# Dense part of the second feed-forward: routing tables in five pieces, the slots' matmuls in tile 6, the down weights loaded from GpSimd, block 0's gathers first

## The chip, the cores and the metric

The kernel runs on one core of one Trainium2 chip. The time is the device time of one execution in microseconds (us). Before the change it was 761.0 us, the median of 3 runs (760.03 to 765.2).

## The reference

Two layers work on x of shape (4, 256, 256): 4 batches of 256 tokens of width 256. Each layer adds attention (16 heads of 16) and a feed-forward with 8 experts, both modulated per batch (adaLN). What the change touches lies in the feed-forward of the second layer. With h the normalized and modulated x:

```python
conf = sigmoid(h @ conf_W.T + conf_b)                # (tokens, 8)
top_bids, sel = top_k(conf * expert_wealth, 2)
routing = softmax(top_bids)
base_g, base_u = h @ base_gate, h @ base_up          # 256 -> 896, the same for all experts
for e in range(8):
    g = base_g + h @ gate_A[e] @ gate_B[e] * 0.25    # rank 64
    u = base_u + h @ up_A[e] @ up_B[e] * 0.25
    z = silu(g) * u
    oe = z @ base_down + z @ down_A[e] @ down_B[e] * 0.25
    out += sum(routing * (sel == e)) * oe            # each token has 2 of the 8 experts
x = x + gb * out
```

## The kernel before

One list of jobs, made by plan(), sets the order of the work. Each engine walks the same list and does its own share of every job (a job without PSUM banks has no share on TensorE), so a job's place in the list is its place on TensorE, VectorE, ScalarE and GpSimd alike, and an engine that waits in one job holds back all its later ones. SyncE (SP) has an order of its own, written out by hand in the function that `block.sync` takes. DMAs of SP are issued in that order; those of GpSimd (POOL) where its jobs stand.

The second feed-forward has two stages. **The dense part** (dense_tiles) computes for all 1024 tokens, in 8 tiles of 128, what does not depend on the expert chosen, and stores it to DRAM:

- xd t: the tile times gate_A and up_A of all experts, 12 matmuls of 512 columns (L1043). ScalarE copies the result to the only buffer `lora_rows_out` (L1305) once the store of tile t-1 has landed; SP stores it (L757, 512 KB).
- bg t and bu t: base gate and base up, 12 matmuls of 448 columns each (L1052). ScalarE copies bg (L1137), VectorE copies bu (L1590), into the two buffers of `base_rows_out` in turn; a copy waits until the store of the copy before the last has landed. SP stores each (L764, 448 KB).

xd, bg and bu take the bank pairs [0,1], [2,3], [4,5] in turn. So in tiles 0 to 5 a group of tile t+1 waits until the same kind of tile t has been copied out. The up groups of tiles 6 and 7 stand behind all others.

Between these groups the list has smaller jobs. The float32 products are made of a rounded part and a rest (three matmuls for one), and the split of the weights is done here: sB e splits the LoRA B weights of expert e (ScalarE L1284 twice, VectorE L1658 twice; SP loads a piece of 448 KB ahead), sA c one of 7 pieces of down_A (ScalarE L1288, GpSimd L1829), sD base_down (ScalarE L1291, GpSimd L1833), sb down_B (ScalarE L1296, VectorE L1665). down_B is loaded (L772) into the buffer of the LoRA B pieces, so after the last sB. Further: op 3, ln 3 and xT 3 finish the attention of batch 3, normalize and transpose it; rt b is the router of batch b (TensorE L997; VectorE L1495 to L1542, which waits twice for a tanh of ScalarE, L1221 and L1223); hs1 b splits the transposed batch (ScalarE L1344, VectorE L1585).

The routing tables sort the 2048 pairs (token, expert) into 23 blocks of 128 slots, each of one expert: oh sums the one-hot picks (VectorE L1597); rk counts ranks by matmuls with `before_me` (TensorE L1060, L1063), and VectorE makes from them each pair's slot, its block, a comparison of the slot with 0 to 127 for each of 16 columns of pairs (L1626), the products with the values to move (L1628), and each block's expert (L1633 to L1637), in one go in job rk; sl is 16 matmuls (L1068) that move token and weight to their slots, and VectorE makes the index tables of the gathers from them (L1641 to L1651).

**The expert blocks** (expert_blocks) then run over the 23 blocks. For block i GpSimd gathers from DRAM the LoRA rows (gather_lora, L1732), the gate and the up rows (gather_base, L1745), and copies the LoRA rows twice side by side (twice, L1740). TensorE transposes them (xt, L1074) and multiplies them with the expert's LoRA B (lb, L1085); VectorE adds the gathered rows (L1679), ScalarE takes silu (L1322), VectorE multiplies (L1689); TensorE transposes the hidden rows (ht, L1093) and multiplies with the down weights (L1103, L1113, L1118); the result is scattered by an adding DMA (L1866). In TensorE's order xt 1 stands before ht 0. The gathers of blocks 0 to 3 (LoRA) and 0 to 2 (base) are issued by GpSimd in job xt 0; those of later blocks once per block in job yb.

## Time and profile before

| | us |
|---|---|
| median of 3 runs | 761.0 |
| the profiled execution | 759.67 |
| its span, first to last instruction | 757.9 |
| TensorE (PE) busy | 681.0 (90% of the span) |
| VectorE (DVE) busy | 524.1 (69%) |
| ScalarE (ACT) busy | 320.5 (42%) |
| GpSimd (POOL) busy | 304.3 (40%) |
| mean granted TensorE clock | 0.966 |

The profile is of one execution. Its rows give busy times of each engine; "[7.54 <-DVE x L1590]" behind a row says that the engine stood idle for 7.54 us before it and what ended that. PEclk is the granted clock of TensorE as a share of its full speed, 2.4 GHz. Times in the rows below are from the start of the span.

### The profile page before, as it was taken

Reading aid. Unit: us, or ns where it says so; the run is one execution under the profiler, and the core shown is the slowest. Engines: PE = TensorE matmul, PEld = TensorE weight load, DVE = VectorE, ACT = ScalarE, POOL = GpSimd, SP = SyncE. Lnnn points to the kernel's source line nnn. Section 1 sums busy time; section 2 is a strip of 40 time slices with the busy share of each in tenths; the row PEclk is TensorE's granted clock in tenths of the full one; section 3 lists DMA queues with packets and bytes.
Section 4 is the critical chain, followed back from the end, with each engine's and each line's share of the span. In section 5 each row is a group of like instructions: output and inputs, shape, how many; then the busy total and the mean of one; then the engine's idle time right before and its main releaser. Section 6 shows DMA issues by size and latency. Waiting matters only on the chain.

```text
span 757.9 us, 13060 instructions
## 1 busy us (share of the span) xinstructions
PE 681.0 (90%) x4732; PEld 585.0 (77%) x4732; DVE 524.1 (69%) x1003; ACT 320.5 (42%) x528; POOL 304.3 (40%) x352
## 2 busy tenths in 40 slices
PE   5959999979999898998999999787936999999993
PEld 2548888968888677877787888676836999999993
DVE  3778797686665775676868578595535777777772
ACT  1333543445544447437273734362731333333330
POOL 5231220015443553435133410001552777777751
PEclk9979999999999999999999999997967999999997
DMA  8452000000000000005200000566653667666652
GB/s 287 131 239 110 1 2 1 1 1 1 1 1 1 1 0 1 1 1 179 86 16 1 16 0 16 191 229 244 231 191 98 175 157 183 152 183 150 184 140 71
DMA packets 23265, 69.66 MB, mean 92 GB/s; under 512 B 3919, under 2 KB 9439, under 8 KB 22675
## 3 DMA queue, kind: packets, MB, share of 16 engines
q1 hardware_dynamic: 14002, 40.18, 15.2%
q0 software_dynamic: 9200, 28.65, 14.5%
q8 instruction: 40, 0.66, 0.4%
q14 instruction: 23, 0.18, 0.1%
HBM read 52.02 MB, written 17.84 MB: 92 GB/s over the span
## 4 chain that ended last, share of the span: by engine, by line
PE 37%; DVE 18%; issue 6%; DMA 3%; ACT 2%; POOL 1%; POOLq 0%; DVEq 0%; SPq 0%; ACTq 0%
PE psum L1085 5%; PE psum L1013 4%; DVE gate_up L1679 4%; DVE hidden L1689 3%; PE psum L1052 3%; PE psum L976 3%; PE psum L1093 2%; PE psum L1030 2%; PE psum L1113 2%; PE psum L903 2%; PE psum L1043 1%; PE psum L912 1%; PE psum L978 1%; PE psum L1074 1%; PE psum L964 1%
## 5 line engine op out<-in xcount | busy, mean ns | idle before, releaser
L1013 PE MATMUL psum<-hT_split,wgu_split 128*128 128x512 f32 x408 | 101.5, 398 | 1.6 <-issue 1.3
L1137 ACT ACTIVATE arena<-psum 96x1024 bf16<-96x1024 bf16 (+5 forms) x96 | 67.8, 739 | 55.7 <-PE psum L903 33.2
L1013 PEld LDWEIGHTS psum<-hT_split,wgu_split 128*128 128x128 f32 x408 | 74.8, 188 | 17.5 <-issue 2.4
L1215 ACT ACTIVATE arena<-psum 128x768 f32<-128x768 f32 x64 | 51.7, 809 | 78.7 <-PE psum L964 78.6
L976 PE MATMUL psum<-arena 128*128 128x256 f32 x256 | 78.6, 389 | 1.6 <-ACT arena L1215 1.6
L1811 POOL TENSOR_TENSOR wgu_split<-expert_weights,wgu_split 128x512 fp32r<-128x512 f32 (+1 forms) x34 | 43.7, 1287 | 89.9 <-ACT wgu_split L1251 89.9
L1113 PE MATMUL psum<-down_split,hidden_split 128*128 128x256 f32 x483 | 72.5, 291 | 0.0
L1475 DVE RECIPROCAL arena<-psum 64x256 f32<-64x256 f32 x32 | 56.3, 1759 | 15.6 <-PE psum L978 15.0
L1454 DVE TENSOR_REDUCE arena<-psum 128x2 f32<-128x512 f32 (+1 forms) x96 | 60.9, 679 | 6.1 <-PE psum L931 5.6
L1113 PEld LDWEIGHTS psum<-down_split,hidden_split 128*128 128x128 f32 x483 | 62.1, 190 | 0.0
L1030 PE MATMUL psum<-wd_split,hidden_split 128*128 128x256 f32 (+1 forms) x408 | 59.6, 296 | 1.0 <-DVE hidden_split L1574 1.0
L1866 POOL DMA_INDIRECT out_sums<-expert_out,block_target x23 | 53.0, 2304 | 17.1 <-DVE expert_out L1715 9.4
L1785 POOL COPY arena<-arena 128x512 bf16<-128x512 bf16 x16 | 9.9, 616 | 114.7 <-DVE arena L1448 114.7
L1030 PEld LDWEIGHTS psum<-wd_split,hidden_split 128*128 128x128 f32 (+1 forms) x408 | 53.1, 191 | 2.7 <-issue 2.0
L961 PE MATMUL psum<-arena 96*128 96x256 bf16 (+1 forms) x256 | 53.7, 248 | 0.0
L978 PEld LDWEIGHTS psum<-arena 128*128 128x128 f32 x256 | 48.6, 190 | 6.6
L964 PE MATMUL psum<-arena 66*128 66x256 bf16 (+1 forms) x256 | 53.6, 247 | 0.0
L978 PE MATMUL psum<-arena 128*128 128x128 f32 x256 | 49.2, 274 | 0.0
L1085 PE MATMUL psum<-lora_b_split,lora_rows_split 128*128 x184 | 45.8, 394 | 2.9 <-DVE lora_rows_split L1670 2.9
L1574 DVE TENSOR_TENSOR hidden_split<-arena,hidden_split 128x512 fp32r<-128x512 f32 (+1 forms) x34 | 26.9, 790 | 27.3 <-ACT hidden_split L1272 27.3
L1052 PE MATMUL psum<-base_high,hT_split 128*128 128x448 f32 x128 | 38.4, 382 | 7.5 <-DVE base_rows_out L1590 7.5
L1322 ACT ACTIVATE gate_up<-gate_up 128x896 f32<-128x896 f32 x23 | 22.0, 956 | 53.8 <-DVE gate_up L1679 53.8
(206 smaller groups left out, 1564.1 us busy)
## 6 DMA issues: line engine op xcount, KB each, us to landing
expert_weights<-in_wgu SPq DMA_DIRECT2D x1, 4224.0 KB, 12.7
lora_rows_dram<-lora_rows_out SPq DMA_DIRECT2D x8, 512.0 KB, 5.3
lora_b<-in_wb SPq DMA_DIRECT2D x8, 448.0 KB, 4.6
gate_rows_dram<-base_rows_out SPq DMA_DIRECT2D x8, 448.0 KB, 4.8
up_rows_dram<-base_rows_out SPq DMA_DIRECT2D x8, 448.0 KB, 2.9
expert_weights<-in_wmod SPq DMA_DIRECT2D x6, 512.0 KB, 7.3
expert_weights<-in_wd SPq DMA_DIRECT2D x1, 2176.0 KB, 18.5
expert_weights<-in_wbase SPq DMA_DIRECT2D x1, 1792.0 KB, 9.2
```

Of the source, the lines that this page charges most:

```text
L961: mm(o, kT[0:NPART * HD, slot(L, b), h * NKV[L] // NH, kc * P:(kc + 1) * P], qT[0:NPART * HD, slot(L, b), h, S - nq:S], start=False, stop= ...
L964: last = mm(o, small["msel"][:, h, :], mT[:, slot(L, b), S - nq:S], start=False, stop=i == 1, skip_group_check=True)
L976: mm(pb[:, 0:S], vpad[:, slot(L, b), 0, h, :], pr[:, pu, at0 + i * S:at0 + (i + 1) * S], start=u % 2 == 0 and i == 0, stop=False)
L978: last = mm(pb[:, P:S], vpad[:, slot(L, b), 1, h, :], pr[:, pu, at1 + i * P:at1 + (i + 1) * P], start=False, stop=u % 2 == 1 and i == 1)
L1013: last = mm(pb, wgs[:, n % 2, w, c, int(kind == "u"), :], hTs[:, d, c, :], start=t == 0, stop=t == len(terms) - 1)
L1030: last = mm(pt[:, banks[t // TB], t % TB * D:(t % TB + 1) * D], h0s[0:rows0(i), n % 2, d, t * P:(t + 1) * P], wd0s[0:rows0(i), n % 2, w, : ...
L1052: last = mm(pt[:, banks[q], 0:IH1], hTs1[b % 2][:, d, c, j * P:(j + 1) * P], wbs1[w][:, c, g, q * IH1:(q + 1) * IH1], start=n == 0, stop=n ...
L1085: last = mm(pt[:, 2 * g + q, 0:IH1], xas[:, d, g, :], wbb[:, :, :, :].rearrange("p e g n -> p (e g n)")[:, bass.ds(expert[i % 2] * (2 * I1 ...
L1113: last = mm(pt[:, 6, 0:D], hks[:, d, c, :], wds[:, w, c, :], start=c == 0 and n == 0, stop=False)
L1137: nc.scalar.activation(dst, src, ACT.Copy).then_inc(done[kind], 1)
L1454: vec.tensor_reduce(mx[:, slot(L, b), j, i * nh:(i + 1) * nh], pb.rearrange("p (h k) -> p h k", h=nh), AX, ALU.max).then_inc(done[kind], 1)
L1475: link(vec.reciprocal(rs[0:P // 2, :], pb[P // 2:P, 0:S]))
```

## The change

In dense_tiles the small jobs stand elsewhere. xT 3 moves from before to after bg 1; rt 3 from after bg 1 to after xd 2; oh from after xd 2 to after bu 2; rk from after bg 2 to after xd 3. VectorE's share of rk ends with the pairs' slots; the rest are new jobs without banks: r2 (after bu 3) the blocks, r3 (after xd 4) the 16 comparisons, r4 (after bu 4) the products, r5 (after xd 5) the blocks' experts. sl moves from after bu 3 to after xd 6. sB 6 stands after bg 6 instead of after xd 6; sb stands behind bu 7 instead of behind bg 7.

The loads of down_A, base_down and down_B leave SP's order. GpSimd issues the first two at the end of its share of op 3, the third in job bg 7, once all LoRA B pieces are split.

In job xt 0 GpSimd issues block 0's three gathers first, each as soon as what it reads is stored, then those of the next blocks.

```diff
--- before.py
+++ after.py
@@ -218,7 +218,7 @@
 
         def beside_dense(todo):
             for kind, *key in todo:
-                job(kind, *key, banks=[] if kind in ("ln", "hs1", "sB", "sA", "sD", "sb", "oh") else None)
+                job(kind, *key, banks=[] if kind in ("ln", "hs1", "sB", "sA", "sD", "oh", "r2", "r3", "r4", "r5") else None)
 
         def tile(t, *then):
             for kind, todo in zip(("xd", "bg", "bu"), then):
@@ -228,15 +228,16 @@
         ring([6, 7])
         L = 1
         tile(0, [("op", L, 3), ("rt", L, 2)], [("sB", 0)], [("ln", L, FFN, 3)])
-        tile(1, [("xT", L, FFN, 3)], [("rt", L, 3), ("sB", 1)], [("hs1", 2)])
-        tile(2, [("oh",)], [("rk",), ("sB", 2)], [("sA", 0)])
-        tile(3, [], [("sB", 3), ("sA", 1)], [("sl",), ("hs1", 3)])
-        tile(4, [("sA", 2)], [("sB", 4), ("sA", 3)], [("sA", 4)])
-        tile(5, [("sA", 5)], [("sB", 5), ("sA", 6)], [("sD",)])
-        tile(6, [("sB", 6)], [])
-        tile(7, [("sB", 7)], [("sb",)])
+        tile(1, [], [("xT", L, FFN, 3), ("sB", 1)], [("hs1", 2)])
+        tile(2, [("rt", L, 3)], [("sB", 2)], [("oh",), ("sA", 0)])
+        tile(3, [("rk",)], [("sB", 3), ("sA", 1)], [("r2",), ("hs1", 3)])
+        tile(4, [("r3",), ("sA", 2)], [("sB", 4), ("sA", 3)], [("r4",), ("sA", 4)])
+        tile(5, [("r5",), ("sA", 5)], [("sB", 5), ("sA", 6)], [("sD",)])
+        tile(6, [("sl",)], [("sB", 6)])
+        tile(7, [("sB", 7)], [])
         job("bu", 6, banks=pair())
         job("bu", 7, banks=pair())
+        job("sb", banks=[])
 
     def expert_blocks():
 
@@ -842,15 +843,9 @@
                 store_base(sp, "bg", t)
                 store_base(sp, "bu", t)
                 load_lora_b(t + 2)
-                if t == 0:
-                    load("wda1", wda1)
-                if t == 2:
-                    load("wd1", wd1)
             for t in (NT - 2, NT - 1):
                 store_lora(sp, t)
                 store_base(sp, "bg", t)
-            sp.wait_ge(wblo_ready, 2 * E)
-            load("wdb1", wdb1)
             for t in (NT - 2, NT - 1):
                 store_base(sp, "bu", t)
             sp.wait_ge(scattered, 16 * NBLK)
@@ -1617,19 +1612,22 @@
                     link(vec.tensor_tensor(pair_pos[:, :, :, :], picks[:, :, :, :],
                                            pick_pos[:, :, :].unsqueeze(2).broadcast_to((P, NT, 2, E)), ALU.mult))
                     link(vec.tensor_reduce(slot_no, pair_pos[:, :, :, :].rearrange("p t k e -> p (t k) e"), AX, ALU.add))
+                elif kind == "r2":
                     link(vec.tensor_tensor(reach[:, :, :], slot_no.unsqueeze(2).broadcast_to((P, 2 * NT, NBLK + 1)),
                                            starts.unsqueeze(1).broadcast_to((P, 2 * NT, NBLK + 1)), ALU.is_ge))
                     vec.tensor_reduce(slot_blk, reach[:, :, :], AX, ALU.add)
                     link(vec.tensor_tensor(pair_blk[:, :, :], reach[:, :, 0:NBLK], reach[:, :, 1:NBLK + 1], ALU.subtract))
                     link(vec.scalar_tensor_tensor(slot_in, slot_blk, -float(P), slot_no, ALU.mult, ALU.add))
+                elif kind == "r3":
                     for n in range(2 * NT):
                         vec.tensor_scalar(pair_slot[:, n, :], slot_iota, slot_in[:, n:n + 1], None, ALU.is_equal)
+                elif kind == "r4":
                     dve.wait_ge(picked_ready, 2)
                     vec.tensor_tensor(pair_val[:, :, :, :],
                                       pair_of.unsqueeze(3).broadcast_to((P, 2 * NT, NVAL, NBLK)),
                                       pair_blk[:, :, :].unsqueeze(2).broadcast_to((P, 2 * NT, NVAL, NBLK)),
                                       ALU.mult).then_inc(pairs_ready, 1)
-
+                elif kind == "r5":
                     link(vec.tensor_tensor(below[:, :, :], first_at.unsqueeze(1).broadcast_to((P, NBLK, E)),
                                            starts[:, 0:NBLK].unsqueeze(2).broadcast_to((P, NBLK, E)), ALU.is_le))
                     link(vec.tensor_reduce(block_ef[:, :], below[:, :, :], AX, ALU.add))
@@ -1801,6 +1799,9 @@
                     inverse_std(key[0])
                 elif kind == "op":
                     inverse_std(step_of(*key[:1], ATT, key[1]) + B)
+                    if key == (1, B - 1):
+                        gp.dma_start(wda1, dram["wda1"]).then_inc(loaded["wda1"], 16)
+                        gp.dma_start(wd1, dram["wd1"]).then_inc(loaded["wd1"], 16)
                 elif kind == "rs":
                     inverse_std(step_of(0, FFN, key[0]) + B)
                 elif kind == "w0":
@@ -1832,24 +1833,31 @@
                     pool.wait_ge(wdhi_ready, 1)
                     gp.tensor_tensor(wds[:, 1, :, :], wd1, wds[:, 0, :, :].bitcast(F32),
                                      ALU.subtract).then_inc(wdlo_ready, 1)
+                elif kind == "bg" and key[0] == NT - 1:
+                    pool.wait_ge(wblo_ready, 2 * E)
+                    gp.dma_start(wdb1, dram["wdb1"]).then_inc(loaded["wdb1"], 16)
                 elif kind == "xt" and key[0] == 0:
 
                     pool.wait_ge(index_ready, 1)
                     pool.wait_ge(xrows_stored, 16 * NT)
-                    for i in range(4):
-                        gather_lora(i)
-                    for i in range(2):
-                        twice(i)
+                    gather_lora(0)
                     for t in range(NT):
                         base_stored(pool, "bg", t)
-                    for i in range(3):
-                        gather_base(i, 0)
+                    gather_base(0, 0)
+                    twice(0)
                     for t in range(NT):
                         base_stored(pool, "bu", t)
                     pool.wait_ge(gates_stored, 16 * B)
                     after_pe(pool, "bu", (NT - 1,))
-                    for i in range(3):
-                        gather_base(i, 1)
+                    gather_base(0, 1)
+                    gather_lora(1)
+                    for i in (1, 2):
+                        for g in range(2):
+                            gather_base(i, g)
+                        if i == 1:
+                            gather_lora(2)
+                            twice(1)
+                    gather_lora(3)
                     twice(2)
                 elif kind == "yb" and key[1] == 2:
                     i = key[0]
```

## Rows read from the trace of the kernel before

**Rows 1.** Busy time by stretch; start:end, length, busy (xinstructions) of each engine, clock, DMA share, GB/s

```profile
core 0: us, PE busy (x) PEld busy (x) DVE busy (x) ACT busy (x) POOL busy (x), PEclk, DMA share, GB/s
480.00:490.00 10.00, 6.91 (x35) 5.85 (x34) 6.12 (x23) 4.76 (x8) 0.67 (x1) 1.00 0.86 276
490.00:500.00 10.00, 10.00 (x53) 8.88 (x51) 6.70 (x27) 4.41 (x8) 0.00 (x0) 1.00 0.95 337
...
510.00:515.00 5.00, 0.00 (x0) 0.00 (x0) 4.83 (x8) 1.57 (x2) 2.05 (x1) 0.61 0.00 0
515.00:520.00 5.00, 4.25 (x11) 3.80 (x12) 2.87 (x3) 0.00 (x0) 0.00 (x0) 0.50 0.72 201
...
600.00:650.00 50.00, 49.38 (x368) 46.19 (x367) 38.73 (x61) 17.53 (x34) 38.81 (x35) 1.00 0.65 163
```

**Rows 2.** Timeline of TensorE; start, busy us, instruction [idle before, what ended it]

```profile
488.63 0.63 PE L893 MATMUL psum<-c_identf,xn 128*128 128x128 f32 x4 [3.09 <-DVE xn L1416]
...
515.75 1.12 PE L1052 MATMUL psum<-base_high,hT_split 128*128 128x448 f32 x2 [7.54 <-DVE base_rows_out L1590]
...
520.40 1.61 PE L1068 MATMUL psum<-x_resid,xn 128*128 128x138 bf16 x16
521.82 0.70 PE L1043 MATMUL psum<-lora_a_high,hT_split 128*128 128x512 f32 x2
...
557.64 0.66 PE L1074 MATMUL psum<-c_identf,lora_rows_twice 128*128 128x128 f32 x2 [5.12 <-POOL lora_rows_twice L1740]
```

**Rows 3.** Timeline of VectorE, the routing tables and what stands behind them

```profile
500.59 0.23 DVE L1605 COPY resid_tmp<-psum 128x72 f32<-128x72 f32 x1
...
504.46 3.62 DVE L1626 TENSOR_SCALAR xn<-c_slots,x_resid 128x128 bf16<-128x128 bf16 x16
508.00 2.45 DVE L1628 TENSOR_TENSOR x_resid<-c_slots,x_resid 128x2208 bf16<-128x2208 bf16 x1
...
511.54 3.16 DVE L1658 TENSOR_TENSOR lora_b_split<-lora_b,lora_b_split 64x896 fp32r<-64x896 f32 x2
```

**Rows 4.** Chain of work that ended last, the handover; start, length, what

```profile
550.44 0.32 SPq L764
550.80 4.01 DMA lora_b<-in_wdb
...
560.60 5.52 DMA up_rows_dram<-base_rows_out
...
567.06 4.93 DMA up_rows<-up_rows_dram,block_token
572.01 1.10 DVE gate_up L1679
```

**Rows 5.** Timeline of ScalarE: second tanh of a router, LoRA copy of tile 2, a split

```profile
494.49 0.21 ACT L1223 ACTIVATE sig<-diff 128x6 f32<-128x6 f32 x1 [1.33 <-DVE diff L1516]
...
499.72 1.03 ACT L1305 ACTIVATE lora_rows_out<-psum 128x1024 f32<-128x1024 f32 x1 [2.55 <-DMA lora_rows_dram<-lora_rows_out]
...
501.62 1.91 ACT L1284 ACTIVATE lora_b_split<-lora_b 64x896 fp32r<-64x896 f32 x2
```

**Rows 6.** Timeline of SP's DMA issues

```profile
479.61 0.82 SPq L769 DMA_DIRECT2D lora_b<-in_wb  x2
...
488.58 0.64 SPq L772 DMA_DIRECT2D arena<-in_wda  x1
489.26 0.85 SPq L757 DMA_DIRECT2D lora_rows_dram<-lora_rows_out  x1
```

**Rows 7.** The page's DMA issues; size of one, median us from issue to landing

```profile
gate_rows_dram<-base_rows_out SPq DMA_DIRECT2D x8, 448.0 KB, 4.8
up_rows_dram<-base_rows_out SPq DMA_DIRECT2D x8, 448.0 KB, 2.9
...
arena<-in_wda SPq DMA_DIRECT2D x1, 1792.0 KB, 9.8
```

**Rows 8.** Timeline of GpSimd: two doublings, a gather's issue

```profile
556.05 2.78 POOL L1740 COPY lora_rows_twice<-lora_rows 128x256 f32<-128x256 f32 x2
...
567.06 0.94 POOL L1745 DMA_INDIRECT up_rows<-up_rows_dram,block_token  x1 [4.59 <-DMA up_rows_dram<-base_rows_out]
```

## The prediction, written before the changed kernel had run

> **What bounds the kernel now.** I read the busy times by stretch first. The expert blocks at the end are full: from 600 to 650 us TensorE is busy 49.38 of 50 us at full clock [rows 1]. The diff touches nothing that TensorE, VectorE or ScalarE does inside a steady block, so the change can only pay in the dense part (about 470 to 552 us) and in the handover to the blocks (552 to 574 us). There the timeline of TensorE shows three holes: 3.09 us before the transpose of batch 3, 7.54 us before the up matmuls of tile 3, and 5.12 us before the first transpose of the blocks [rows 2]. The large hole ends with a copy on VectorE (L1590). VectorE's timeline says why that copy was late: the routing tables start at 500.59 and run, in its program order, up to the LoRA split at 511.54; then comes the split (3.16 us), and only at its end, 514.7, the copy of tile 2's up half [rows 3]. The hole costs twice: the granted clock, 1.00 before, falls to 0.61 and then 0.50 (1.2 of 2.4 GHz) behind it, and stays there through tile 3's up matmuls and the slots' matmuls (515.75 to 521.8) [rows 1, 2].
>
> The chain of waits shows the handover: load of the down LoRA weights (4.01 us), their splits on ScalarE and VectorE, the two last up copies behind those splits, their stores (5.52 us), the gather of block 0's up rows (4.93 us), and at 572.01 the add that needs them [rows 4]. The last dense matmul had ended at 557.64 - 5.12 = 552.5; I call this E. So 19.5 us lie between E and the add.
>
> **Part 1, the order of the dense part.** Three terms bound it: TensorE's own work, the transfers, and the copies that wait in order.
>
> TensorE alone: from 521.82 [rows 2], the start of tile 4, to E=552.5 lie 12 matmul groups with no hole. The same groups follow in the new order, plus the slots' matmuls, which took 1.42 us at half clock (521.82 - 520.40) and so 0.7 us at full clock. The question is when tile 4 starts.
>
> Tile 1: the base gate matmuls now stand ahead of the transpose and cover most of the 3.09 us hole (they need 2.4 us). The transpose would end at about 489.4, the up matmuls at 491.8, tile 2's first group at 494.6.
>
> Then the transfers decide. ScalarE's copy of tile 2's LoRA rows waits for the store of tile 1's, which landed at 499.72 [rows 5]. Up to and with that store, issued at 489.26 [rows 6], SP had queued 5.56 MB since 479.6 (from the tensors' shapes: three LoRA B pieces and three base stores of 0.46, two LoRA stores of 0.52, 0.39 of sums, and 1.83 of down A), and the DMA engines were never idle: 276 and 337 GB/s [rows 1]. Now GpSimd issues down A and the down weights together, right after its work for batch 3 at about 480.7, so 2.75 MB are in flight before most of SP's stores. Bounds: if SP's transfers went as if GpSimd's weren't there, 3.74 MB at 0.33 MB/us from 481.5 (issue at 479.61 [rows 6] and some 2 us to start) land at 493 to 494; if all of GpSimd's go ahead, it is 499.72 plus 0.92 MB / 0.33 = 502.5. I take 502, since down A was already ahead in the old queue and the row is thus the nearest case, minus half a us of issue time that SP saves (0.64 for the load of down A [rows 6]).
>
> The Trainium skill (DMA: Bandwidth & Descriptors, section Queues, rings and completion order) has each DMA engine alternate between the queues that have work, packet by packet. By it GpSimd's loads also slow the earlier stores, and by equal shares the store in question would still land near 502; the sum would be the same within 0.5 us. No transfer of GpSimd overlaps these stores in this trace, so it doesn't show that sharing.
>
> From that landing S the new order is a chain: copy of the LoRA rows 1.03; the router of batch 3, which has moved behind this copy on ScalarE, and needs two tanh there, the second 1.33 us behind the first with VectorE's steps between them [rows 5], some 1.8 in all; the base gate copy 0.9; the LoRA B split 1.9 on ScalarE [rows 5] and 1.1 more on VectorE; the up copy 1.08; the one-hot sum 0.2. At S + 8.1 TensorE can do the rank matmuls (0.3), on which it now waits in order: a new hole. It had ended tile 3's LoRA group at S + 4.8, so the hole is some 3 us. Then base gate and base up of tile 3, 4.9 us. Tile 4 starts at S + 13.3 = 515.3, against 521.82: **6.5 us gained**. If S is 494 or earlier, TensorE has no such wait and its own work ends tile 3 at 508.2: 13.6 us.
>
> The tables in pieces cost no new work, the same instructions stand in five places. VectorE has per tile a split (2.2) and an up copy (1.08); tile 4 adds the 16 comparisons (3.62) and the 2208-wide product (2.4) [rows 3], so 9.3 us against a tile of 7.6. It catches up in tile 5, whose own piece is 1.3 us. By this count the up copy of tile 4 ends about when TensorE wants the banks, and the product some 3 us before the slots' matmuls. I cost the lag at nothing, the cover being the 5 us of LoRA and gate matmuls between two up groups; without it (splits that take 3.16 instead of 2.2, as at 511.54) 1 to 3 us are lost. The slots' matmuls cost 0.7. Down A is wanted by ScalarE at about 507 and lands before that.
>
> **Part 2, the down LoRA weights from GpSimd and their split last.** Their split leaves the up copies' way. Copy 6 runs when its matmuls end. Copy 7 needs the buffer of gate store 7, which was issued at 550.44 = E - 2.1; with 4.8 us to land it is free at E + 2.7, and the copy ends at E + 3.8. The store takes 2.9 (the median of up stores [rows 7]) to 5.52 us [rows 4]; I take the middle, E + 8.1. GpSimd needs 0.94 to start the gather (566.12 to 567.06), and this 4.93 [rows 4]: the add starts at E + 13.9 instead of E + 19.5, **5.6 us gained** (4.3 to 7.6). The other legs are earlier: GpSimd waits for the last split at E - 1.5 to issue the load, by the 4.01 us of the old load [rows 4] it lands near E + 3, and the splits, the block's transposed rows and its LoRA matmuls follow by about E + 10.
>
> **Part 3, block 0's gathers first.** Block 0's up gather no longer has others of its group beside it, which I have not counted as a gain. Behind it stand two LoRA gathers, three base gathers and a doubling, 1.25 us each, before block 1's transposes, which TensorE has ahead of block 0's hidden transposes. The doubling took up to 1.4 us here [rows 8]. That comes to the time when the hidden rows are ready, give or take: I cost it at 0.3 us (0 to 1.5).
>
> **Sum.** 6.5 - 0.7 + 5.6 - 0.3 = 11.1 us. The profiled execution took 759.67 (span 757.9, 1.8 around it), so 748.5 for it; the median of the three runs is 761.0, 1.3 above it, and it is the median I predict: **749.8**.
>
> **The rivals.** *SP's stores are not held up.* GpSimd's loads share the engines but SP's stores land as if alone, S = 494. For: SP's queue is shorter by 2.75 MB. Against: the DMA engines were saturated already. The gain is 13.6 - 0.7 + 5.6 - 0.3 = 18.2 us, 742.8.
>
> *Only the tail pays.* The hole at tile 3 is replaced by others: the wait for the one-hot sum behind the router, and VectorE's lag in tile 4, with the clock falling again. 3 us of idleness left the clock at 1.00 at 488, 7.5 did not [rows 1, 2]. Two holes of 2.5 and 3 us within 15 us are between the two. If it falls, some 5 us of matmuls run at half rate and cost 2.5, and the lag 3 more: 11.1 - 5.5 = 5.6 us, 755.4. If the stage gains nothing, 756.
>
> *Slower: down A late.* ScalarE takes the first down A split in order, right ahead of tile 3's LoRA copy. If the load lands after 507, everything behind it is late by the same amount, and from 518 on (507 plus the 11 us of gain) the kernel is slower. The old load of 1.8 MB took 9.8 us on SP [rows 7]; a plain load of that size on GpSimd isn't in the trace, where GpSimd builds a gather of 128 rows in 0.94 us [rows 8]. At 896 pieces of 2 KB that would be 6.7 us of building, so landing by 500; only four times that delay turns the sign. At 526 it would give 769. The Trainium skill (SBUF — State Buffer, section SBUF: two separate sides) says that GpSimd can't write descriptors while VectorE is in a two-port mode, which speaks for this rival; no plain load of GpSimd in this trace shows it.
>
> **How the numbers follow.** My forecast (gain of 8.5 to 14) 0.52; stores not held up (14 to 19) 0.22; only the tail pays (3 to 8.5) 0.20; slower 0.06. About 1% (7.6 us) can be told from no change. Faster by over that takes the first two and a quarter of the third, 0.79; within it 0.15; slower 0.06. The range reaches from 742 (all of the second case) to 755.5 (most of the third).
>
> **What would show it.** The 7.54 us hole of TensorE before tile 3's up matmuls is gone, with no stretch at 0.50 from 510 to 522. A shorter wait stands before the rank matmuls. The store of tile 1's LoRA rows lands near 502; if it lands near 494, the second case holds. Tile 4 starts near 515. The last up copy ends under 4 us after the last dense matmul, and the add of block 0's up rows starts about 14 us after it. I am wrong if ScalarE is found waiting for down A, or TensorE for the pair tables.

## The result, and the profile after

The changed kernel takes a median of 757.0 us (753.4 to 759.1), the kernel before, run beside it on the same chips, 761.05 us. The ratio is 0.9934, with a 95% interval of 0.9913 to 0.9954: 5.0 us faster (3.5 to 6.6). The forecast was 749.8 us in a range of 742 to 755.5. The kernel became faster, but by less than half of the 11.1 us, and the time lies outside the range. The profiled execution took 756.1 us (759.67 before).

The two traces have to be laid over each other with care. Batch 3's output projection starts at 477.51 us in the new trace and at 475.08 in the old. Nothing before it was changed; over all thirteen traces of this study this start lies between 475.08 and 478.16. So I count from this start in both. Four marks then tell the story: tile 4's first matmul, E (the end of the last dense matmul), the add of block 0's up rows, and the same add of block 1.

```
us from the start of batch 3's     before   forecast    after
output projection
tile 4 starts                       46.7      40.2       37.6
E                                   77.4      71.6       75.0
add of block 0's up rows            96.9      85.5       90.0
from there to block 1's add          8.2       8.5        8.75
```

"Forecast" is the prediction's own times less 475.08. Tile 4 gained 9.1 us in this execution, where 6.5 were forecast (the experiments show how far this mark scatters). From tile 4 to E the old kernel needed 30.7 us, the forecast 31.4, the new kernel 37.4: six us went there. The handover gained 4.5 of the 5.6 us.

TensorE's timeline of the changed kernel (start, busy us, instruction, and in brackets the idle time before it with what ended it) shows the holes:

```profile
477.51 1.97 PE L982 MATMUL psum<-arena 128*128 128x256 f32 x8 [1.21 <-DVE arena L1472]
...
509.88 0.35 PE L1055 MATMUL psum<-resid_tmp,c_slots 128*128 128x64 bf16 x8 [1.71 <-DVE resid_tmp L1592]
...
515.15 0.63 PE L1038 MATMUL psum<-lora_a_high,hT_split 128*128 128x512 f32 x2
...
540.59 1.06 PE L1038 MATMUL psum<-lora_a_high,hT_split 128*128 128x512 f32 x2 [3.44 <-DVE base_rows_out L1585]
...
560.91 0.66 PE L1069 MATMUL psum<-c_identf,lora_rows_twice 128*128 128x128 f32 x2 [8.40 <-POOL lora_rows_twice L1738]
...
570.21 0.66 PE L1069 MATMUL psum<-c_identf,lora_rows_twice 128*128 128x128 f32 x2 [4.27 <-POOL lora_rows_twice L1738]
```

E is 560.91 - 8.40 = 552.51. The 7.54 us hole of [rows 2] is gone, as intended, and the hole before the rank matmuls is only 1.71 us. But tile 7's first matmul (540.59) waits 3.44 us for an up copy on VectorE, and takes 1.06 us where the same form takes 0.63 in tile 4. The busy times by stretch (columns as in [rows 1]) show the clock:

```profile
500.00:505.00 5.00, 5.00 (x19) 4.50 (x18) 4.32 (x19) 2.03 (x5) 0.00 (x0) 0.67 0.72 218
505.00:525.00 20.00, 18.29 (x94) 15.78 (x93) 16.65 (x46) 13.15 (x17) 6.11 (x4) 1.00 0.73 254
525.00:540.00 15.00, 12.04 (x68) 10.04 (x66) 14.77 (x11) 10.21 (x11) 12.23 (x5) 1.00 0.38 129
...
541.00:545.00 4.00, 4.00 (x12) 3.20 (x11) 2.82 (x8) 0.00 (x0) 0.00 (x0) 0.60 0.86 255
```

From 541 to 545 TensorE is busy all the time at a granted clock of 0.60 of 2.4 GHz, 1.6 us of lost work. Hole and clock are 5.0 of the six us. From 525 to 540 VectorE is busy 14.77 of 15 us. Its timeline names the reason:

```profile
530.59 1.45 DVE L1631 TENSOR_TENSOR resid_tmp<-resid_tmp,c_ranks 128x184 f32<-128x184 f32 x1
532.07 0.35 DVE L1633 TENSOR_REDUCE block_expert_f<-resid_tmp 128x23 f32<-128x184 f32 x1
532.45 0.78 DVE L1634 TENSOR_SCALAR block_expert_f<-block_expert_f 128x23 f32<-128x23 f32 x1
533.26 4.04 DVE L1635 CAST block_expert<-block_expert_f 128x23 uint32<-128x23 f32 x1
537.33 2.20 DVE L1656 TENSOR_TENSOR lora_b_split<-lora_b,lora_b_split 64x896 fp32r<-64x896 f32 x2
539.46 1.08 DVE L1585 COPY base_rows_out<-psum 128x896 f32<-128x896 f32 x1
...
567.52 1.09 DVE L1677 TENSOR_TENSOR gate_up<-psum,up_rows 128x896 f32<-128x896 f32 x1 [0.46 <-DMA up_rows<-up_rows_dram,block_token]
```

A cast of 128x23 elements (L1635) took 4.04 us. It stands in the experts' table (job "r5"), which the change put ahead of tile 5's split and up copy. GpSimd's timeline has, at the same time, an instruction of the same length, the subtraction of the down weights' split:

```profile
483.05 1.21 POOL L1803 DMA_DIRECT2D arena<-in_wda  x1
484.27 0.64 POOL L1804 DMA_DIRECT2D arena<-in_wd  x1
...
524.02 9.17 POOL L1830 TENSOR_TENSOR lora_down_a_split<-arena,lora_down_a_split 128x512 fp32r<-128x512 f32 x4 [2.54 <-ACT lora_down_a_split L1283]
533.22 4.04 POOL L1834 TENSOR_TENSOR down_split<-arena,down_split 128x1792 fp32r<-128x1792 f32 x1
...
552.16 1.05 POOL L1730 DMA_INDIRECT lora_rows<-lora_rows_dram,block_lora_row  x1 [0.31 <-issue]
...
562.86 0.97 POOL L1743 DMA_INDIRECT up_rows<-up_rows_dram,block_token  x1 [2.09 <-DMA up_rows_dram<-base_rows_out]
```

The subtraction runs from 533.22 to 537.26, the cast from 533.26 to 537.30. The operations ahead of the cast are slow too, beside GpSimd's shorter subtractions of down_A: L1631 takes 1.45 us and L1634 0.78, where the kernel before, with GpSimd idle, has 0.34 and 0.18. L1634 ends at 533.23, just behind the last of those subtractions (533.19). The late up copy of tile 5 (539.46) has a second effect, on SP's queue, which waits in order (its DMA issues, then ScalarE's copy of tile 7's LoRA rows):

```profile
540.56 0.32 SPq L765 DMA_DIRECT2D up_rows_dram<-base_rows_out  x1
...
541.40 0.64 SPq L758 DMA_DIRECT2D lora_rows_dram<-lora_rows_out  x1
```

```profile
501.02 1.02 ACT L1300 ACTIVATE lora_rows_out<-psum 128x1024 f32<-128x1024 f32 x1 [0.81 <-DMA lora_rows_dram<-lora_rows_out]
...
534.34 1.03 ACT L1300 ACTIVATE lora_rows_out<-psum 128x1024 f32<-128x1024 f32 x1 [1.20 <-DMA lora_rows_dram<-lora_rows_out]
...
546.76 1.03 ACT L1300 ACTIVATE lora_rows_out<-psum 128x1024 f32<-128x1024 f32 x1 [6.85 <-DMA lora_rows_dram<-lora_rows_out]
```

Tile 6's LoRA rows were copied by 535.37, but their store went out at 541.40, behind the store of up half 5. ScalarE, which needs that buffer again, stood idle for 6.85 us, and gate copy 7, with its store, came late. The chain that ended last of the changed kernel answers to [rows 4]:

```profile
550.71 2.49 DMA gate_rows_dram<-base_rows_out
...
553.29 1.10 DVE base_rows_out L1585
...
554.41 7.50 DMA up_rows_dram<-base_rows_out
```

The last up store takes 7.50 us to land here, against 5.52 in [rows 4].

### The profile page after: what moved, and what is told of

It reads as the page before. It is cut to its first block, busy times and chain, and to the rows that moved or that the text cites. A ratio compares the mean times of both kernels' runs of the same rounds, so it can differ in the third digit from the quotient of the medians.

```text
span 754.3 us, 13062 instructions
## 1 busy us (share of the span) xinstructions
PE 685.0 (91%) x4732; PEld 586.8 (78%) x4732; DVE 528.1 (70%) x1003; ACT 320.3 (42%) x528; POOL 309.8 (41%) x355
## 3 DMA queue, kind: packets, MB, share of 16 engines
q1 hardware_dynamic: 12802, 36.90, 13.9%
## 4 chain that ended last, share of the span: by engine, by line
PE 33%; DVE 18%; issue 7%; DMA 4%; ACT 2%; POOL 2%; POOLq 0%; DVEq 0%; SPq 0%; ACTq 0%
PE psum L1080 5%; PE psum L1008 4%; DVE gate_up L1677 3%; DVE hidden L1687 3%; PE psum L971 3%; PE psum L1025 2%; PE psum L1088 2%; PE psum L1108 2%; PE psum L898 2%; DMA gate_rows_dram<-base_rows_out 2%; DVE lora_b_split L1656 1%; PE psum L907 1%; PE psum L973 1%; PE psum L1069 1%; PE psum L959 1%
## 5 line engine op out<-in xcount | busy, mean ns | idle before, releaser
L1874 POOL DMA_INDIRECT out_sums<-expert_out,block_target x23 | 53.2, 2313 | 17.3 <-DVE expert_out L1713 13.8
L973 PEld LDWEIGHTS psum<-arena 128*128 128x128 f32 x256 | 49.0, 192 | 6.9
L1569 DVE TENSOR_TENSOR hidden_split<-arena,hidden_split 128x512 fp32r<-128x512 f32 (+1 forms) x34 | 26.9, 790 | 27.3 <-ACT hidden_split L1267 27.3
L971 PEld LDWEIGHTS psum<-arena 128*128 128x128 f32 x256 | 39.6, 193 | 3.6 <-ACT arena L1210 2.0
## 6 DMA issues: line engine op xcount, KB each, us to landing
expert_weights<-in_wgu SPq DMA_DIRECT2D x1, 4224.0 KB, 12.8
```

The source lines that it names most:

```text
L971: mm(pb[:, 0:S], vpad[:, slot(L, b), 0, h, :], pr[:, pu, at0 + i * S:at0 + (i + 1) * S], start=u % 2 == 0 and i == 0, stop=False)
L973: last = mm(pb[:, P:S], vpad[:, slot(L, b), 1, h, :], pr[:, pu, at1 + i * P:at1 + (i + 1) * P], start=False, stop=u % 2 == 1 and i == 1)
L1874: gp.indirect_dma_start(acc, bass.IndirectOffsetOnAxis(ap=block_to[:, i:i + 1], axis=0), yst[:, i % 2, :], None, compute_op=ALU.add).then_ ...
```

## The experiments

Eleven kernels, each timed in five rounds beside the kernel before, in three groups. The kernel before took 761.62 us beside the first group (sd_late, ab_on_sp, order_only, sb_last_only), 760.33 beside the second (sd_rk, r5_early, wdb_on_sp, old_gathers) and 760.21 beside the third. Where I set kernels of different groups against each other, I use the ratios. The offsets are those of the table above.

```
kernel        us      ratio [95%]               tile 4  to E   to add  block 1
after         756.98  0.9934 [0.9913, 0.9954]    37.6   37.4   15.0    8.75
sd_late       753.92  0.9892 [0.9861, 0.9923]    39.4   32.0   16.9    8.0
ab_on_sp      758.07  0.9945 [0.9923, 0.9967]    41.5   37.0   16.0    8.2
order_only    763.71  1.0023 [1.0000, 1.0046]    41.5   37.1   20.2    7.4
sb_last_only  761.3   0.9999 [0.9985, 1.0013]    46.4   30.7   18.2    8.2
sd_rk         754.79  0.9917 [0.9897, 0.9937]    35.6   36.7   17.7    8.4
r5_early      750.88  0.9873 [0.9853, 0.9892]    38.2   31.9   15.7    8.9
wdb_on_sp     754.56  0.9915 [0.9890, 0.9940]    37.9   37.3   13.9    8.9
old_gathers   759.19  0.9981 [0.9963, 0.9999]    39.1   35.9   20.3    7.35
sd_pieces     753.67  0.9913 [0.9894, 0.9932]    40.6   32.1   16.5    8.8
r5_hT         750.55  0.9859 [0.9837, 0.9881]    39.2   31.9   13.8    7.8
r5_hT_pre     750.23  0.9866 [0.9844, 0.9887]    39.4   31.9   15.1    8.2
```

A trace is one execution, and outside the stretch that the edits touch it scatters in places of its own: the start of batch 3's output projection (above), and the last 20 us, which take 20.6 to 20.8 us behind the last block's add in eight of the thirteen traces and 22.0 to 22.4 in the five others (sd_late, ab_on_sp, order_only, old_gathers, r5_hT). The blocks between take 7.48 to 7.53 us each, but for a few. Two of the marks scatter as well. Five kernels have the same code up to tile 4 (the changed kernel, wdb_on_sp, old_gathers, sd_late, sd_pieces), and start it at 37.6, 37.9, 39.1, 39.4 and 40.6: the changed kernel's trace is the earliest of them. Five have the same code behind E (the changed kernel, r5_early, sd_pieces, sd_late, sd_rk) and reach the add 15.0, 15.7, 16.5, 16.9 and 17.7 us behind it. E itself, counted from the output projection, is steadier: 75.0, 75.2 and 75.0 in the changed kernel, wdb_on_sp and old_gathers, which are alike up to there. So the offsets say what an edit does to its stretch, and the timed rounds what it does to the kernel.

"To E" counts from tile 4's first matmul, "to add" from E, "block 1" from the add of block 0's up rows to that of block 1.

**Does the subtraction hold the cast?** The split of the down weights (job "sD", with GpSimd's subtraction behind ScalarE's part) goes from tile 5 to tile 6, so that the long subtraction no longer stands beside the experts' table. The shorter subtractions of down_A still do.

```diff
-        tile(5, [("r5",), ("sA", 5)], [("sB", 5), ("sA", 6)], [("sD",)])
-        tile(6, [("sl",)], [("sB", 6)])
+        tile(5, [("r5",), ("sA", 5)], [("sB", 5), ("sA", 6)], [])
+        tile(6, [("sl",)], [("sB", 6), ("sD",)])
```

> The changed kernel with the split of the base down weights (ScalarE 1.7 us, GpSimd 4.04 us) after tile 6's gate group instead of after tile 5's up group. Theory L (lock): VectorE's tables for the blocks' experts are held by GpSimd's long subtraction (a cast of 0.18 us took 4.04 beside it), and this makes the copy of up 5 late. Then the 3.44 us hole of TensorE before tile 7's LoRA group is under 0.5 us, no half clock from 540 to 544, the last dense matmul ends about 5 us earlier, and the time is 751 to 753. Theory W (work): VectorE simply has too much to do from tile 3 to tile 5 (9.3 us against a tile of 7.6); then a hole of 2 us or more stays and the time is 755 to 757.

Measured: 753.92 us. VectorE's timeline of this kernel:

```profile
533.84 0.18 DVE L1635 CAST block_expert<-block_expert_f 128x23 uint32<-128x23 f32 x1
...
536.18 1.08 DVE L1585 COPY base_rows_out<-psum 128x896 f32<-128x896 f32 x1
```

The cast takes 0.18 us, the hole before tile 7 is gone, and tile 4 to E takes 32.0 us, against 31.4 in the forecast. E comes 71.35 us behind the output projection instead of 75.0. The time, 0.9 us above the range expected, falls by 3.1 us in the medians and by 3.2 in the ratios, whose intervals still touch.

**The same work earlier, or in smaller pieces.** Two more ways to part the two instructions. In the first the experts' table goes to tile 3; VectorE has all its work as before.

```diff
-        tile(3, [("rk",)], [("sB", 3), ("sA", 1)], [("r2",), ("hs1", 3)])
+        tile(3, [("rk",), ("r5",)], [("sB", 3), ("sA", 1)], [("r2",), ("hs1", 3)])
-        tile(5, [("r5",), ("sA", 5)], [("sB", 5), ("sA", 6)], [("sD",)])
+        tile(5, [("sA", 5)], [("sB", 5), ("sA", 6)], [("sD",)])
```

> The changed kernel with the tables of the blocks' experts made right after the ranks (tile 3) instead of in tile 5; the base down split stays where the changed kernel has it. Theory L (lock): no VectorE operation with SBUF operands stands beside GpSimd's 4.04 us subtraction ahead of the copy of up 5, so the hole before tile 7 is under 0.5 us and the time 752.5 to 755, as with the split moved. Theory W (too much work on VectorE in tiles 3 to 5): the same work lies ahead of that copy, so the hole stays at 2 us or more and the time at 756 to 758.

Measured: 750.88 us, a ratio of 0.9873 (from four executions), better than the 752.5 to 755 expected; its interval lies clear of the changed kernel's. That VectorE had too much to do between tiles 4 and 7, wherever the table's last piece stands in the time before them, is refuted for this size of piece: no work was taken away, and the hole before tile 7 is gone. VectorE and SP in this kernel:

```profile
512.53 0.18 DVE L1635 CAST block_expert<-block_expert_f 128x23 uint32<-128x23 f32 x1
...
531.05 4.17 DVE L1656 TENSOR_TENSOR lora_b_split<-lora_b,lora_b_split 64x896 fp32r<-64x896 f32 x2
535.14 1.08 DVE L1585 COPY base_rows_out<-psum 128x896 f32<-128x896 f32 x1
...
536.46 2.72 DVE L1643 TENSOR_SCALAR resid_tmp<-x_resid 128x23 f32<-128x23 f32 x1
```

```profile
536.25 0.32 SPq L765 DMA_DIRECT2D up_rows_dram<-base_rows_out  x1
...
537.09 0.64 SPq L758 DMA_DIRECT2D lora_rows_dram<-lora_rows_out  x1
...
546.41 0.32 SPq L765 DMA_DIRECT2D gate_rows_dram<-base_rows_out  x1
```

Up copy 5 is 4.3 us earlier than in the changed kernel, tile 6's LoRA store likewise (537.09 against 541.40), and so is gate store 7 (546.41 against 550.71). One premise of the expectation was wrong: GpSimd still holds VectorE here. Its subtractions stand beside the LoRA B split ahead of up copy 5 (4.17 us, 2.20 alone) and beside a small operation of the slots behind it (2.72 us, 0.18 alone). These 2 us ahead of the copy fit into the time that TensorE leaves for it; the changed kernel's didn't.

In the second, GpSimd does its subtraction as seven instructions of 256 columns.

```diff
+  pe.wait_ge(wdlo_ready, IC1)                             # TensorE, instead of 1
-  gp.tensor_tensor(wds[:, 1, :, :], wd1, wds[:, 0, :, :].bitcast(F32), ALU.subtract).then_inc(wdlo_ready, 1)
+  for c in range(IC1):
+      gp.tensor_tensor(wds[:, 1, c, :], wd1[:, c, :], wds[:, 0, c, :].bitcast(F32),
+                       ALU.subtract).then_inc(wdlo_ready, 1)
```

> The changed kernel with GpSimd's one subtraction of 1792 columns (4.04 us) as seven of 256 columns in the same place; nothing is moved. Theory L (lock held for a whole instruction): VectorE's small operations of the experts' table then wait at most one piece, under 0.8 us each, so the four of them (0.35, 0.34, 0.18, 0.18 us of their own) end at least 1.5 us earlier against TensorE's tile 6, the hole before tile 7 falls from 3.4 to under 2 us, and the time is 753 to 756. Rival: VectorE waits again before every piece, the total is the same, hole 3 us or more and 756.5 to 758.

Measured: 753.67 us, as expected. The ratio, 0.9913 [0.9894, 0.9932], isn't clear of the changed kernel's, so here the gain is shown by the trace (no hole before tile 7) and not by the times. VectorE's and GpSimd's timelines:

```profile
533.30 0.97 DVE L1634 TENSOR_SCALAR block_expert_f<-block_expert_f 128x23 f32<-128x23 f32 x1
534.30 0.18 DVE L1635 CAST block_expert<-block_expert_f 128x23 uint32<-128x23 f32 x1
534.51 2.63 DVE L1656 TENSOR_TENSOR lora_b_split<-lora_b,lora_b_split 64x896 fp32r<-64x896 f32 x2
...
538.39 0.79 DVE L1643 TENSOR_SCALAR resid_tmp<-x_resid 128x23 f32<-128x23 f32 x1
539.10 0.78 DVE L1644 TENSOR_TENSOR block_weight<-x_resid 128x23 f32<-128x23 f32 x1
```

```profile
534.53 6.70 POOL L1835 TENSOR_TENSOR down_split<-arena,down_split 128x256 fp32r<-128x256 f32 x7 [0.29 <-ACT down_split L1286]
```

The seven pieces started at 534.53, after the table was done, so they say nothing of the cast itself. What they met is the LoRA B split, which starts at the same moment and takes 2.63 us (2.20 alone), and the slots' small operations, 0.79 us and less (0.18 alone). In ab_on_sp (next) the same split starts just behind the one long subtraction and takes 5.94. The hold-up follows the length of the instruction beside it. The price is GpSimd's: 6.70 us for the seven, with their waits, where the one took 4.04.

**Down A and the down weights back on SP.**

```diff
-  if key == (1, B - 1):     # GpSimd
-      gp.dma_start(wda1, ...) ; gp.dma_start(wd1, ...)
+  if t == 0: load("wda1", wda1)      # SP, behind load_lora_b(t + 2)
+  if t == 2: load("wd1", wd1)
```

> The changed kernel with the loads of down A and of the base down weights back in SP's order at their old places (tiles 0 and 2). Theory T (transfers): GpSimd's early loads hold up SP's first stores, gate store 0 landed at 495.8 and made ScalarE idle for 5.9 us; with the loads on SP the store lands some 4 us earlier, but down A then stands ahead of tile 1's LoRA store, which lands within 1.5 us of where it is now; down weights 0.9 MB later. Time within 1.5 us of the changed kernel (757). Rival: the early loads cost more than that, and the time falls to 754 or less; or they pay, and it rises to 759 or more.

Measured: 758.07 us. Tile 4 starts at 41.5, where five kernels with both loads on GpSimd and otherwise the same code have 37.6 to 40.6. So the two loads on GpSimd are worth 0.9 to 3.9 us there, and at E (78.5 behind the output projection against 75.0 to 75.2) 3.3 to 3.5. The hole before tile 7 is as long (3.32 us), but here it is not the cast that was held, which takes 0.18, but the split behind it:

```profile
536.82 5.94 DVE L1660 TENSOR_TENSOR lora_b_split<-lora_b,lora_b_split 64x896 fp32r<-64x896 f32 x2
```

The medians differ by 1.1 us only and the intervals of the ratios overlap, so the traces show a gain and the times don't settle its size.

**The order of the dense part alone.** The kernel above, with the last down load back on SP and its split in tile 7 as before, and the old order of gathers.

```diff
-        tile(7, [("sB", 7)], [])
+        tile(7, [("sB", 7)], [("sb",)])
-        job("sb", banks=[])
+  # SP, ahead of the last two up stores
+  sp.wait_ge(wblo_ready, 2 * E) ; load("wdb1", wdb1)
+  # GpSimd: gather_lora 0-3, twice 0-1, gather_base gate 0-2, up 0-2
```

> Only the new order of the dense jobs and the tables in pieces; loads on SP, down B's split and GpSimd's gathers as in the kernel before. Theory: the dense part ends 2 to 3 us earlier after batch 3's attention (the rest was given back at tile 7), the handover is the old one of 19.5 us: 758 to 759. Rival: the order alone brings nothing and all of the measured gain is the handover: 760.5 to 762. Rival: it brings 5 us and the handover nothing: 756.

Measured: 763.71 us, a ratio of 1.0023, outside all three expected ranges. I had expected a gain of some us, and there is none. Tile 4 starts 5.2 us earlier than before the change, and all of it is lost again: 37.1 us from there to E, which comes 1.1 us later than before the change. The cast shows why (VectorE, then TensorE):

```profile
536.08 4.01 DVE L1640 CAST block_expert<-block_expert_f 128x23 uint32<-128x23 f32 x1
```

```profile
543.38 1.22 PE L1043 MATMUL psum<-lora_a_high,hT_split 128*128 128x512 f32 x2 [3.43 <-DVE base_rows_out L1590]
```

**The handover alone: down LoRA weights from GpSimd, their split last.** The kernel before with this part.

```diff
-        tile(7, [("sB", 7)], [("sb",)])
+        tile(7, [("sB", 7)], [])
         job("bu", 6, banks=pair())
         job("bu", 7, banks=pair())
+        job("sb", banks=[])
-  sp.wait_ge(wblo_ready, 2 * E) ; load("wdb1", wdb1)      # SP
+  elif kind == "bg" and key[0] == NT - 1:                 # GpSimd
+      pool.wait_ge(wblo_ready, 2 * E) ; gp.dma_start(wdb1, ...)
```

> The kernel before with only the down B weights loaded by GpSimd and split last; dense order, tables and gathers as before. Theory: the time from the last dense matmul to the add of block 0's up rows falls from 19.5 by 4 to 5.5 us, and the time to 755.5 to 757. Rival: with the old gathers (four LoRA gathers ahead) block 0's gate and up rows come no earlier, under 2 us gained: 759 to 761.

Measured: 761.3 us, ratio 0.9999 [0.9985, 1.0013]: nothing, as the rival had it. E to the add is 18.2 us where the prediction had 13.9 for this part; the 1.2 us that the trace shows against the kernel before aren't seen in the times. The last up store has landed by 558.6 here, but GpSimd issues the up gather only at 564.53, behind four LoRA gathers, two doublings and three gate gathers.

**The changed kernel with the old order of gathers.** Loads and splits stay as changed.

```diff
-  gather_lora(0); <gates stored>; gather_base(0, 0); twice(0); <ups stored>; gather_base(0, 1); ...
+  gather_lora(0..3); twice(0..1); <gates stored>; gather_base(0..2, 0); <ups stored>; gather_base(0..2, 1)
```

> The changed kernel with GpSimd's gathers in the old order (four LoRA gathers, two doublings, three gate gathers, three up gathers). Theory: block 0's up rows can't be gathered before the last up store has landed, and the old order has the other gathers done by then, but they share the DMA engines with the last stores; the add of block 0 comes 1 to 3 us later than in the changed kernel, block 1's transposes no longer wait (0.7 us back): 757.5 to 759. Rival: the new order of the gathers brings nothing, 756 to 757.5.

Measured: 759.19 us, 0.2 above the expected range; E to the add is 20.3 us instead of 15.0, of which 1.4 come back at block 1. The ratios put it 3.6 us behind the changed kernel, with intervals that don't overlap. GpSimd's timeline has the up gather later though the last up copy is as early as in the changed kernel (553.38 against 553.29), and VectorE's shows once more which operation the subtraction can hold, this time L1634:

```profile
564.52 0.94 POOL L1743 DMA_INDIRECT up_rows<-up_rows_dram,block_token  x1 [0.30 <-issue]
```

```profile
533.66 3.66 DVE L1634 TENSOR_SCALAR block_expert_f<-block_expert_f 128x23 f32<-128x23 f32 x1
537.35 0.18 DVE L1635 CAST block_expert<-block_expert_f 128x23 uint32<-128x23 f32 x1
```

The up gather ends no wait for a store (0.30 us of idle time, "issue"): it stands behind the gathers and doublings ahead of it in the queue. So the earlier up copies of part 2 are worth nothing until block 0's gathers go first, and the two together give 4.5 us in the changed kernel's trace. Part 3 without part 2 was not run. By the trace of the kernel before I would expect nothing of it: there GpSimd had its queue behind it at 562.5 and waited until 567.06 for the store [rows 8].

**The last down load on SP.** The rest as changed.

```diff
-  elif kind == "bg" and key[0] == NT - 1:                 # GpSimd
-      pool.wait_ge(wblo_ready, 2 * E) ; gp.dma_start(wdb1, ...)
+  sp.wait_ge(wblo_ready, 2 * E) ; load("wdb1", wdb1)      # SP, ahead of the last two up stores
```

> The changed kernel with the load of the down B weights on SP again, between the last gate store and the last two up stores. Theory C (crowding): after the last dense matmul 0.5 MB of down B, 1.4 MB of stores and 0.5 MB of gate rows are in flight together and each lands late; on GpSimd's queue down B also stands ahead of block 0's LoRA gather (7.5 us from issue to landing). On SP the gather lands earlier but the last up stores wait behind down B: the time from the last dense matmul to the add stays within 1 us of 15.0, and the whole at 757 within 1.5. Rival Q: being ahead on GpSimd's queue is the whole delay, and the add comes 2 us earlier or more: 755 or less.

Measured: 754.56 us, below the expected 755.5 to 758.5 and within the rival's 755 or less; E to the add is 13.9 us, 1.1 less, where the rival had 2 or more. Where this load is issued from isn't what the change gains by; on SP it is if anything better by 1.1 us at the add. Ratios of 0.9915 [0.9890, 0.9940] and 0.9934 [0.9913, 0.9954] overlap, so that is not settled.

**The rank matmuls later as well.** With sd_late, the one-hot sums' job "rk" one place later in tile 3, to close the hole before it.

```diff
-        tile(3, [("rk",)], [("sB", 3), ("sA", 1)], [("r2",), ("hs1", 3)])
+        tile(3, [], [("rk",), ("sB", 3), ("sA", 1)], [("r2",), ("hs1", 3)])
```

> The kernel with the base down split after tile 6's gate group, and the rank matmuls moved from before to after tile 3's gate group. Theory H (the hole before the rank matmuls, 3.8 us there, is a wait for the one-hot sum on VectorE, and the half clock from 509 to 512 follows it): the gate group's 2.4 us cover most of it, the hole is under 1.6 us, tile 4 starts 2.5 to 4 us earlier counted from batch 3's output projection, and the time is 750 to 752. Rival: tile 4's start is set by the copies and transfers behind it, the hole only moves to tile 3's up group or tile 4's LoRA group, time as with the split alone, 753.5 to 755.

Measured: 754.79 us, no better than sd_late. Tile 4 starts at 35.6, the earliest of all, and a new hole takes it back (VectorE, then TensorE):

```profile
519.64 4.85 DVE L1623 TENSOR_SCALAR xn<-c_slots,x_resid 128x128 bf16<-128x128 bf16 x16
```

```profile
528.86 0.67 PE L1047 MATMUL psum<-base_high,hT_split 128*128 128x448 f32 x2 [3.20 <-DVE base_rows_out L1585]
```

The 16 comparisons take 4.85 us, beside two of GpSimd's down_A subtractions, where they took 3.62 in [rows 3], and the up copy behind them is late. When TensorE gets ahead, VectorE becomes the bound of this stretch, and the hole only moves.

**Down LoRA weights loaded much earlier.** On top of r5_early: they go into the buffer of the transposed inputs, free once the splits of batch 3 are done, and are split in tile 7 ahead of the last LoRA B split.

```diff
+  elif kind == "sB" and key[0] == 5:                      # GpSimd
+      pool.wait_ge(htlo1_ready, B) ; gp.dma_start(wdb1, ...)
-        tile(7, [("sB", 7)], [])
+        tile(7, [("sb",), ("sB", 7)], [])
-        job("sb", banks=[])
```

> The kernel with the experts' table made in tile 3, and the down B weights loaded by GpSimd already in tile 5, into the buffer of the transposed input (free after batch 3's split), and split in tile 7 ahead of the last LoRA B piece. Theory C (crowding in the handover): with 0.5 MB less in flight after the last dense matmul, and no split between the last up copy and block 0's transposed rows, block 0's LoRA gather lands in 5 us or less instead of 7.5, and the add of block 0's up rows comes 1.5 to 3 us sooner after the last dense matmul than the 15.7 of the experts' table alone: 748 to 749.5. Rival: the last up store and its gather set that time alone, and the added split in tile 7 delays the copy of up 6: 750.5 to 752.

Measured: 750.55 us, where 748 to 749.5 were expected and 750.5 to 752 by the rival. E to the add is 13.8 us, 1.9 less than in r5_early, but E is 1.05 us later, because tile 4 starts 1.0 later behind a rank hole of 3.80 us. GpSimd's subtractions hold the LoRA B split (4.17 us) and the slots' small operation (2.72) as in r5_early, and TensorE has no hole from it. What the early load changes is the last up store: it lands in 2.98 us, where r5_early has 7.45. But up copy 7 ends 5.2 us behind E instead of 2.6, as ScalarE splits the down LoRA weights ahead of gate copy 7. The time is that of r5_early within the measurement: 0.9859 [0.9837, 0.9881] against 0.9873 [0.9853, 0.9892]. The trace reaches block 1's add 1.8 us earlier from the mark, so a gain of that size may be there, but the rounds don't show it.

**With block 1's LoRA gather and doubling ahead of block 0's up gather.**

```diff
   gather_lora(0)
+  gather_lora(1)
   ...
   twice(0)
+  twice(1)
```

> The same, and block 1's LoRA gather and doubling ahead of the wait for the last up store. Theory: block 1's transposes no longer wait for GpSimd (4.3 us of TensorE's idle time before them, of which 0.5 to 1 us was on the path), so 0.5 to 1 us less than the kernel sent with it: 747.5 to 748.5. Rival: the second LoRA gather delays block 0's gate and up gathers as much as it saves: equal within 0.5 us.

Measured: 750.23 us. The wait before block 1's transposes is gone, what stands there waits for block 0's hidden rows, and block 0's add is 1.2 us later from E. Nothing is gained or lost that five rounds can tell.

Three versions (r5_early and the last two) are thus 1.3 to 1.4% under the kernel before and, by the ratios, 4.6 to 5.7 us under the changed kernel, with intervals clear of it; r5_early is the smallest edit of them.

## Why the prediction was wrong

**The step that failed** is "I cost the lag at nothing", for VectorE in tiles 4 to 6, with "1 to 3 us" as the price without the cover. I counted operations at their durations when alone, 1.3 us for the last piece of the tables. In the changed kernel that piece took 6.7 us (530.59 to 537.30), because GpSimd's subtractions, which the new order brings to the same time, held it. Tile 4 to E took 6.0 us more than forecast: 3.44 of hole, 1.6 by the clock behind it, and 1.0 that I haven't traced, of which some 0.6 stay when the hole is gone. Three kernels that move the table or the subtraction, or cut the subtraction up, bring tile 4 to E from 37.4 to 31.9, 32.0 and 32.1 us, against my 31.4, and E itself from 75.0 to 70.1, 71.35 and 72.7. That tile 4 starts later in these three is not what helps: ab_on_sp and order_only start it at 41.5 and have the hole. That GpSimd's instruction held VectorE's is thus shown; by what in the hardware is not something that a duration tells. The Trainium skill (SBUF — State Buffer, section SBUF: two separate sides) describes a port pair that VectorE and GpSimd share as an exclusive lock: a VectorE instruction in a two-port mode or with two SBUF inputs and a GpSimd instruction can't hold it at once, the one that starts first has it for its whole length and the other blocks. The traces agree with it: the cast takes 0.18 us alone and 4.04 from 0.04 us behind the start of a subtraction of 4.04, and the slots' small operations take up to 0.79 beside pieces of 6.70 / 7 = 0.96 each with their waits.

The trace of the kernel before had the same thing in it. Its LoRA B splits take 2.20 us when GpSimd is idle, and one of them 4.17, beside this very subtraction (VectorE, then GpSimd):

```profile
541.99 4.17 DVE L1658 TENSOR_TENSOR lora_b_split<-lora_b,lora_b_split 64x896 fp32r<-64x896 f32 x2 [2.09 <-ACT lora_b_split L1284]
```

```profile
540.03 4.06 POOL L1833 TENSOR_TENSOR down_split<-arena,down_split 128x1792 fp32r<-128x1792 f32 x1
```

The prediction saw a split of 3.16 instead of 2.2 as well, but didn't ask what made it so.

**Tile 4's start** was forecast at 6.5 us earlier and came 9.1 us earlier. The landing S of tile 1's LoRA store was to be at 502, 26.9 us after the mark; the copy behind it starts at 501.02, which is 23.5. In the eight experiments with these loads on GpSimd that copy starts at 23.45 to 24.8. So the store was held up less than by my estimate, but still by 4.5 us or more beyond the rival without any hold-up (494, 18.9). (The prediction's list for this queue counts three base stores; SP had issued two, and its 5.56 MB are right with two.) From S to tile 4 it was 14.1 us where I had 13.3. The hole before the rank matmuls is there, at 1.71 us and not 3, but in this the changed kernel's trace had luck: in eight of the other kernels, six of them with the same code up to there, it is 2.59 to 3.83. Over the five traces with the same code tile 4 gains 6.1 to 9.1 us, so the forecast of 6.5 was a fair one. GpSimd's loads took longer to land than SP's (12.8 and 14.8 us on the page of the profile against 9.8 in [rows 7]), which is what transfers that slow each other would show; no row shows in which proportion.

**The handover** gained 4.5 us instead of 5.6. E + 13.9 became E + 15.0. I had the last up copy at E + 3.8 and its store landing at E + 8.1. The copy ended at E + 1.9 (553.29 + 1.10 - 552.51), better than that, but the store took 7.50 us, above both my bounds of 2.9 and 5.52: this term of the sum was sized too small. The other up store, the down LoRA load and block 0's LoRA and gate gathers are issued in the 3.1 us before it. Two of these bear on it. Without the down LoRA load, but with the gate gather just ahead, the store takes 2.98 and 3.04 us (r5_hT, r5_hT_pre); with the load, but the gate gather only later, 4.03 (sb_last_only); with both and the same order of gathers 6.11 to 9.17. These kernels differ in other issue times too, so which transfer delays which is not shown.

**Where the gain of parts 2 and 3 comes from** I had wrong as well, in a way that the sum alone hides. I gave part 2 all of 5.6 us and said of part 3 that its gain was "not counted". Part 2 alone gives nothing that the times show (sb_last_only: E to add 18.2 us), and without part 3 the changed kernel has 20.3 us there. In the old order the queue of gathers would have stood in the way as soon as the stores were early. I had left out what [rows 8] hint at: the wait of 4.59 us that ends at 567.06 hides the queue in front of it, which was done only at 562.5.

**Part 3's cost** was 0.3 us (0 to 1.5); block 1's add comes 8.75 us behind block 0's instead of 8.2, so 0.55, and TensorE has the 4.27 us hole before block 1's transposes that I had described.

**The sum as measured**: 9.1 - 6.7 + 4.5 - 0.55 = 6.35 us up to block 1, less 2.4 us by which the untouched stretch ahead of it was longer in this execution and 0.3 behind it, makes 3.6, which is what the profiled executions differ by; the medians differ by 4.1 and the ratio gives 5.0. Whether any of those 2.4 us belongs to the change is open. With the failed step taken out, r5_early has 8.5 - 1.2 + 3.8 - 0.7 = 10.4 us, and a time of 750.9, against the 749.8 of the forecast.

**Of the rivals**, "only the tail pays" (755.4) gave nearly the right time, with VectorE's lag and a fallen clock as its mechanism. Its 3 us of lag and 2.5 of clock stand against 3.44 and 1.6 measured. But it had the place wrong (tile 4, in exchange for the hole at tile 3) and knew nothing of the cause, GpSimd's hold, so the near hit is partly luck. Its name is wrong too: the tail's gain is the smaller one, and tile 4's start is early. I gave it 0.20. Down A was not late for ScalarE in any kernel.

## What to carry to other kernels

When a reordering spreads VectorE's work over a stretch, lay GpSimd's instructions of the new order beside it, and price each VectorE operation that can be held, short ones too, at up to the length of the GpSimd instruction that it meets, not at its length when alone. If the late operation guards a buffer or a store in an in-order queue, add what stands behind it: here one cast of 0.18 us became a hole of 3.44 us on TensorE, 1.6 us at a lower clock and a wait of 6.85 us on ScalarE. And two edits on one path aren't to be priced apart: an earlier store pays only if the gather behind it is next in its queue.

## What the runs showed of the hardware

- Operations of 128x23 elements took 0.18 us alone and 4.04, 4.01 or 3.66 us beside GpSimd's subtraction of 128x1792 (4.04 us). Which one is held changes between kernels: the cast of the table in the changed kernel and order_only, the operation before it in old_gathers and wdb_on_sp, the split behind it (5.94 us instead of 2.20) in ab_on_sp.
- TensorE's granted clock fell below 1.00 behind holes of different sizes. Before the change a hole of 3.09 us left it at 1.00 [rows 1, 2]. In the changed kernel it was 0.67 from 500 to 505, with holes of 0.75 and 0.99 us in the 10 us before, and it stayed at 1.00 from 505 to 525 over the hole of 1.71 us at 509.88. In sd_late the hole of 3.81 us ahead of 509.04 came with 0.66 from 508 to 513:

```profile
508.00:513.00 5.00, 3.96 (x20) 3.63 (x21) 3.45 (x14) 0.00 (x0) 0.79 (x1) 0.66 0.69 198
```

  Before tile 7 old_gathers and wdb_on_sp both have a hole of 2.48 us; from 541 to 545 the granted clock is 1.00 in the one and 0.60 in the other. The length of the last hole alone doesn't say whether the clock falls; what does is open.
- A plain load of 1792 KB from GpSimd took 1.21 us to issue (483.05) and 12.8 us to land, beside SP's stores; the same load from SP 0.64 and 9.8 us [rows 6, 7].
- An up store of 448 KB took 2.9 us in the median before, and 7.50 us among the transfers of the handover; 2.98 where the down LoRA load wasn't among them.
